# Front block and feed-forward part of a four-layer kernel made one block, with turns, weight splits and code unpacking moved

## The chip, the cores and the metric

The kernel runs on one core of a Trainium2 chip. The metric is the device time of one execution, in microseconds (us); lower is better. Engines are called by their names: TensorE (PE in the profile), VectorE (DVE), ScalarE (ACT), GpSimd (POOL), SyncE (SP, which only issues transfers here).

## What is computed

Four layers, each an attention and a feed-forward part, all added to x (8 x 128 x 512, float32). Only the first layer (L0) is touched by the change:

```python
x = x + _L0_xattn_ref(_layernorm(x), ctx_4096, ...)   # attention over channels, 16 heads, then a small MLP
x = x + _L0_ffn_ref(_layernorm(x), w1, mean_w1, w2, mean_w2, w3, mean_w3)

def _binary_diff_weight(w, base):
    d = w - base
    coeff = jnp.mean(jnp.abs(d))
    return base + coeff * jnp.sign(d)
gate = einsum(hidden, W1); up = einsum(hidden, W3)
h = silu(gate) * up                                    # INTER = 1792
return einsum(h, W2)
```

The last layer's feed-forward part (L3) multiplies with weights that are looked up by 4-bit codes. They depend on no activation, so the kernel unpacks them on VectorE during L0's feed-forward part.

## The kernel before

**Front block** (`channel_attention`, L543). It handles x in 8 samples b of 128 rows, one slot for each. In slot b TensorE makes 16 transposed score products T0 to T15 (`pe_turned`, L353), ScalarE their exponentials (`act_exp`, L434), TensorE denominators (L363) and messages (L370) in four groups h, with the scores of sample b + 1 (`pe_scores`, L332) and the MLP of sample b - 1 (`pe_mlp_x` L382, `pe_mlp_message` L389, `pe_mlp_out` L394) between them; VectorE takes row maxima (L485), and at a slot's start divides by the denominators of the sample before (`dve_normalise`: reciprocal L499, product L504). T(j) waits for exponential j - 2. Each engine has its own program; the order on each is written out by hand, and semaphores join them. Work on an engine waits behind whatever stands ahead of it.

In the last slot (b = 7) there are no next scores. There the feed-forward part is made ready. The mean of |w - base| is summed, `pe_total` and `dve_coefficients` make the three coefficients from it. Each sample k of x is normalised by VectorE (`Ffn.dve_normalise`, L872, called xn(k) here), turned on TensorE (`pe_turn`, L882), copied by ScalarE to a rounded high part (`act_take`, XH, L888), and VectorE subtracts to get the low part (`dve_split`, XLO, L893). x(6) and x(7) become final only when the MLPs of samples 6 and 7 are added (`dve_add`, L508); statistics (L158, L161) and GpSimd's `pool_rstd` (L192 to L195) come between.

**Weights** come in tiles of 128 of the 1792 columns: 14 tiles with W1 and W3 (first = 0), then 14 with W2 (first = 2). For each: SyncE loads RW and RB (`sp_load`, L860) when the WLO two tiles back is done; GpSimd takes the difference (`pool_diff`, L865); ScalarE its sign (`act_sign`, L910); VectorE multiplies by the coefficient and adds (`dve_weights`, L929); ScalarE rounds to the high part WH (`act_high`, L919); VectorE subtracts to get WLO (L932). The front block does this for tile 0 in its last slot, and the difference for tile 1.

**Feed-forward block** (`Ffn.run`, L1000). Tile 0: `pe_gate_up_first` runs 24 matmuls (L944) for samples 0 to 3, then turns x(7), waits for XLO(7), and runs 24 for samples 4 to 7. Tiles 1 to 13: `pe_gate_up`, 48 matmuls each (L957). ScalarE's Silu (L964) and VectorE's `dve_hidden` (L969) take the result. VectorE's order in a tile j is: weights of tile j + 1, unpacking (`dq.dve`), `dve_hidden`. Unpacking: bits in tile 0, the last bits and the codes in tile 1, then 64 units of select and multiply (L1122, L1132, L1135), 6 a tile from tile 2 on. The down part (L989) runs behind all 14 tiles.

A block ends when all engines have reached its end.

Of the kernel before, what the change touches and what calls it, by code (L numbers as in the profile page):

```python
# [26 lines left out]
P = 128  # L27
# [170 lines left out]
def channel_attention(nc, s, t):  # L198
# [344 lines left out]
    with nc.Block() as block:  # L543
        @block.sync
        def _(sp):
# [27 lines left out]
            for p in range(2):  # L573
                ffn.sp_load(sp, 0, 0, p)

        @block.gpsimd
        def _(pool):
# [23 lines left out]
            fe.pool_rstd(pool, NB - 2, 0)  # L601

        @block.tensor
        def _(pe):
# [94 lines left out]
            ffn.pe_turn(pe, 6)  # L699

        @block.scalar
        def _(act):
# [24 lines left out]
            def slot(b, p):  # L727
                for j in range(J):
# [22 lines left out]
            for b in range(NB):  # L751
                slot(b, b % 2)
            ffn.act_take(act, 5)
            for h in range(2):
                act_relu(act, NB - 1, h)
            ffn.act_take(act, 6)

        @block.vector
        def _(dve):
# [22 lines left out]
            def last_slot(b, p):  # L782
# [47 lines left out]
            ffn.dve_normalise(dve, 6)  # L830
            ffn.dve_split(dve, 6)
            dve_add(dve, NB - 1)


class Ffn:
# [89 lines left out]
    def dve_weights(self, dve, first, j, p):  # L925
        s, part, n, v = self.s, self.part, self.step(first, j), self.nc.vector
# [3 lines left out]
        last.then_inc(self.wp_done, 1)  # L930
        dve.wait_ge(self.whi_done, n + 1)
        v.tensor_tensor(part(s.WLO, first, p), part(s.RB, first, p), part(s.WH, first, p).bitcast(F32), ALU.subtract).then_inc(self.wlo_done, 1)  # L932

    def pe_gate_up_first(self, pe):
        s, nc = self.s, self.nc
        pe.wait_ge(self.wlo_done, 1)
        for h in range(2):
            if h:
                self.pe_turn(pe, NB - 1)
                pe.wait_ge(self.xlo_done, NB)  # L940
            for m, ready in enumerate((self.g_ready, self.u_ready)):
                for c in range(DC):
                    for k, (w, x) in enumerate(((s.WH, s.XH), (s.WH, s.XLO), (s.WLO, s.XH))):
                        last = nc.tensor.matmul(s.ps[:, 2 * m + h, :], w[:, 0, m, c * P:(c + 1) * P], x[:, c, 4 * h:4 * h + 4, :].rearrange("p b t -> p (b t)"),  # L944
                                                start=(c == 0 and k == 0), stop=(c == DC - 1 and k == 2))
                if h:
                    last.then_inc(ready, 1)
# [47 lines left out]
    def run(self):  # L995
        nc, s, t, I = self.nc, self.s, self.t, self.I
        fe, ps = s.front, s.ps
        dq = dequantise(nc, s, t)

        with nc.Block() as block:  # L1000
            @block.gpsimd
            def _(pool):
                def diff(first):
                    return lambda j, p: self.pool_diff(pool, first, j, p)
                fe.pool_rstd(pool, NB - 1, 1)
                with pool.Fori(1, PAIRS) as i:
                    for p in range(2):
                        self.pool_diff(pool, 0, 2 * i + p, p)
                slots(pool, diff(2), I)
                for handle in s.retired:  # L1010
# [1536 lines left out]
```

## Time and profile before

| | us |
|---|---|
| median of 3 runs | 893.54 (888.63 to 894.55) |
| profiled execution | 900.17 |
| its span | 898.4 |
| TensorE busy | 829.1 |
| VectorE busy | 584.9 |
| ScalarE busy | 339.6 |
| GpSimd busy | 236.8 |

The span is the time from the first to the last instruction in the profile. A row of a timeline gives start, duration, engine, line, operation and count, and in brackets how long the engine had been idle and what released it. Neighbouring equal instructions are merged to one row, and the ends of matmuls are modelled, so that neighbours overlap. Slot 6 begins at 188.4, slot 7 at 212.5, the feed-forward block at 253.7, and its gate/up tiles end at about 415 us.

### The profile page before, as it was taken

How to read it: one execution, taken by the hardware profiler on the slowest of the kernel's cores; microseconds unless marked ns; L12 is line 12 of the kernel's file. 1: busy time of each engine (PE TensorE's matmuls, PEld its weight loads, DVE VectorE, ACT ScalarE, POOL GpSimd, SP SyncE). 2: the span in 40 equal slices, each digit the busy share in tenths (PEclk: the TensorE clock that was granted, in tenths of full speed). 3: DMA queues.
4: the chain of work that ended last, by engine and by line, in shares of the span. 5: the costliest groups of instructions: out<-in, count | busy, mean ns of one | idle time of the engine just before them, and what ended most of it. 6: DMA issues, size and time to landing. Idle time of an engine off the chain costs nothing. (4 is left out here: it accounts for less than half of the span.)

```text
span 898.4 us, 11629 instructions
## 1 busy us (share of the span) xinstructions
PE 829.1 (92%) x3990; PEld 531.7 (59%) x3990; DVE 584.9 (65%) x1013; ACT 339.6 (38%) x578; POOL 236.8 (26%) x297
## 2 busy tenths in 40 slices
PE   7889999997989999998999898998888999999997
PEld 6634444443367778787888445875655665465444
DVE  3767777667548888884555723687557676766552
ACT  1546666665432222223332233431333333333410
POOL 3445554552012222211221002112212323231221
PEclk8989999998999999999999999999999999999999
DMA  8774444512022222223321670002331011110000
GB/s 209 255 232 162 170 167 167 176 36 94 1 69 79 93 93 94 93 74 120 136 93 47 241 281 1 1 1 51 88 122 36 19 30 48 47 27 22 12 12 24
DMA packets 34167, 83.64 MB, mean 93 GB/s; under 512 B 7170, under 2 KB 13188, under 8 KB 31012
## 3 DMA queue, kind: packets, MB, share of 16 engines
q1 hardware_dynamic: 31216, 79.34, 27.1%
q10 hardware_dynamic: 2900, 3.66, 1.4%
q8 instruction: 28, 0.46, 0.2%
q14 instruction: 23, 0.19, 0.1%
HBM read 65.54 MB, written 2.10 MB: 75 GB/s over the span
## 5 line engine op out<-in xcount | busy, mean ns | idle before, releaser
L485 DVE TENSOR_REDUCE mx<-ps 128x4 f32<-128x512 f32 x128 | 84.3, 686 | 41.2 <-PE ps L332 40.4
L865 POOL TENSOR_TENSOR RW<-RW,RB 128x1024 f32<-128x1024 f32 (+1 forms) x28 | 53.9, 1926 | 177.4 <-DMA RB<-in_base 177.4
L434 ACT ACTIVATE PT<-ps 128x512 f32<-128x512 f32 x128 | 73.6, 597 | 55.7 <-PE ps L353 55.2
L919 ACT ACTIVATE WH<-RB 128x1024 fp32r<-128x1024 f32 (+1 forms) x28 | 23.7, 848 | 146.7 <-DVE RB L929 107.0
L1771 ACT ACTIVATE PT<-ps 128x512 f32<-128x512 f32 x64 | 38.2, 596 | 99.3 <-PE ps L1589 99.2
L353 PE MATMUL ps<-Q,KB 128*128 128x512 f32 x128 | 67.0, 542 | 4.2 <-ACT Q L438 2.3
L332 PE MATMUL ps<-KB,Q 96*128 96x512 f32 x128 | 57.3, 464 | 11.5 <-DVE mx L485 7.0
L957 PE MATMUL ps<-XH,WH 128*128 128x512 f32 x208 | 65.3, 395 | 2.4 <-DVE WLO L932 2.0
L957 PE MATMUL ps<-XLO,WH 128*128 128x512 f32 x208 | 64.2, 390 | 0.0
L957 PE MATMUL ps<-XH,WLO 128*128 128x512 f32 x208 | 64.0, 389 | 0.0
L932 DVE TENSOR_TENSOR WLO<-RB,WH 128x1024 fp32r<-128x1024 f32 (+1 forms) x28 | 32.4, 1159 | 46.9 <-ACT WH L919 46.9
L2023 POOL TENSOR_TENSOR be_var<-be_mv,eps 128x1 f32<-128x1 f32 x40 | 7.9, 197 | 209.0 <-DVE be_mv L1919 208.9
L353 PEld LDWEIGHTS ps<-Q,KB 128*128 128x128 f32 x128 | 24.6, 194 | 52.7 <-ACT PT L434 32.7
L1940 DVE TENSOR_REDUCE mx<-ps 128x4 f32<-128x512 f32 x64 | 41.7, 683 | 13.1 <-PE ps L1566 10.0
L989 PE MATMUL ps<-WH,HH 128*128 128x512 f32 x112 | 45.1, 403 | 2.6 <-DVE HLO L979 2.6
L109 POOL TENSOR_TENSOR SW<-SW,SB 128x3072 f32<-128x3072 f32 x7 | 47.4, 6766 | 0.0
L531 POOL TENSOR_TENSOR KB<-KP,mask 96x512 fp32r<-96x512 f32 x32 | 32.3, 1038 | 53.7 <-PE ps L353 46.2
L957 PEld LDWEIGHTS ps<-XH,WH 128*128 128x128 f32 x208 | 38.2, 188 | 13.9 <-DVE WLO L932 4.1
L929 DVE SCALAR_TENSOR_TENSOR RB<-SG,coeff,RB 128x512 f32<-128x512 bf16 x42 | 43.1, 1053 | 2.7 <-ACT SG L910 2.7
L989 PE MATMUL ps<-WLO,HH 128*128 128x512 f32 x112 | 44.8, 400 | 0.0
L989 PE MATMUL ps<-WH,HLO 128*128 128x512 f32 x112 | 44.8, 400 | 0.0
L957 PEld LDWEIGHTS ps<-XLO,WH 128*128 128x128 f32 x208 | 39.0, 188 | 8.3
(321 smaller groups left out, 1802.0 us busy)
## 6 DMA issues: line engine op xcount, KB each, us to landing
SW<-in_w SPq DMA_DIRECT2D x7, 1536.0 KB, 6.7
SB<-in_base SPq DMA_DIRECT2D x7, 1536.0 KB, 9.9
Q<-QH SPq DMA_DIRECT2D x120, 64.0 KB, 2.0
RW<-in_w SPq DMA_DIRECT2D x14, 512.0 KB, 3.8
RB<-in_base SPq DMA_DIRECT2D x14, 512.0 KB, 4.6
Q<-QL SPq DMA_DIRECT2D x60, 64.0 KB, 2.0
RW<-in_w SPq DMA_DIRECT2D x14, 256.0 KB, 3.0
RB<-in_base SPq DMA_DIRECT2D x14, 256.0 KB, 3.3
```

The source lines that it names most:

```text
L109: nc.gpsimd.tensor_tensor(s.SW[:, p, :, :, :], s.SW[:, p, :, :, :], s.SB[:, p, :, :, :], ALU.subtract).then_inc(diff_done, 1)
L332: nc.tensor.matmul(ps[:, j % 2, :], Q[0:96, p, g, q * P:(q + 1) * P], KB[0:96, p, g, :], start=True, stop=True).then_inc(s_ready, 1)
L353: nc.tensor.matmul(ps[:, 2 + j % 2, :], KB[:, p, g, h * P:(h + 1) * P], Q[:, p, g, :], start=True, stop=True).then_inc(t_ready, 1)
L434: nc.scalar.activation(s.PT[:, j % DEPTH, :], ps[:, 2 + j % 2, :], ACT.Exp, scale=SCALE).then_inc(exp_done, 1)
L485: nc.vector.tensor_reduce(s.mx[:, q, g, 0:HL], ps[:, j % 2, :].rearrange("p (h k) -> p h k", h=HL), AX.X, ALU.max).then_inc(s_taken, 1)
L865: self.nc.gpsimd.tensor_tensor(part(s.RW, first, p), part(s.RW, first, p), part(s.RB, first, p), ALU.subtract).then_inc(self.diff_done, 1)
L929: last = v.scalar_tensor_tensor(s.RB[:, p, m, :], s.SG[:, p, m, :], s.coeff[:, first + m:first + m + 1], s.RB[:, p, m, :], ALU.mult, ALU.add)
L932: v.tensor_tensor(part(s.WLO, first, p), part(s.RB, first, p), part(s.WH, first, p).bitcast(F32), ALU.subtract).then_inc(self.wlo_done, 1)
L957: last = self.nc.tensor.matmul(self.s.ps[:, 4 * p + 2 * m + h, :], w[:, p, m, c * P:(c + 1) * P], x[:, c, 4 * h:4 * h + 4, :].rearrange("p ...
L989: last = self.nc.tensor.matmul(self.s.ps[:, q, :], tokens(h), w[:, p, 0, :], start=(not has_before(j, 1) and k == 0), stop=(not has_after( ...
L1771: nc.scalar.activation(s.PT[:, j, :], ps[:, T_BANK, :], ACT.Exp, scale=16 ** -0.5).then_inc(exp_done, 1)
L1940: nc.vector.tensor_reduce(s.mx[:, q:q + 2, g, :], ps[:, S_BANK + j % 2, :].rearrange("p (q h k) -> p q h k", q=2, h=2), AX.X, ALU.max).the ...
```

## The change

- The front block and the feed-forward block become one block: `Ffn.run` is cut into `program_sp`, `program_pool`, `program_pe`, `program_act` and `program_dve`, which are called at the end of each engine's program in the front block.
- In the last slot TensorE's turns of x(0) to x(4) stand behind T6, T8, T10, T12 and T14 instead of T1, T3, T5, T7 and T9, and `pe_total` at j = 16 instead of 11. ScalarE's takes move along (after exponentials 7 to 15 instead of 2 to 10).
- The turn of x(6) stands ahead of `pe_mlp_out` of sample 7 instead of behind it.
- GpSimd's first two differences wait for XLO(0) to XLO(3).
- `dve_weights` is cut into `dve_multiply` and `dve_low`. For tile 0 the multiply stands behind the statistics of x(6), and WLO behind xn(6), ahead of the split of x(6). ScalarE's sign of tile 0 stands behind the slot, its high part behind the take of x(5).
- In tile 0 of gate/up the turn of x(7) stands behind 12 matmuls instead of 24, and the order is gate and up for samples 0 to 3, then gate and up for 4 to 7.
- The codes are loaded behind the first Silu instead of at the block's start, and all unpacking is a tile later (bits in tile 1, codes in tile 2, units from tile 3 on: 6 in each, 4 in tile 13).

```diff
@@ channel_attention
+            ffn.program_sp(sp)
...
+            pool.wait_ge(ffn.xlo_done, 4)
             for j in range(2):
                 ffn.pool_diff(pool, 0, j, j)
             fe.pool_rstd(pool, NB - 2, 0)
+            ffn.program_pool(pool)
...
                 for h in range(2):
                     pe_mlp_message(pe, b, h)
+                ffn.pe_turn(pe, 6)
                 for h in range(2):
                     pe_mlp_out(pe, b, h)
...
-                        if j in (1, 3, 5, 7, 9):
-                            ffn.pe_turn(pe, j // 2)
-                        elif j == 11:
+                        if j in (6, 8, 10, 12, 14):
+                            ffn.pe_turn(pe, j // 2 - 3)
+                        elif j == 16:
                             ffn.pe_total(pe)
...
             mlp(NB - 1)
-            ffn.pe_turn(pe, 6)
+            ffn.program_pe(pe)
...
-                        if j in (2, 4, 6, 8, 10):
-                            ffn.act_take(act, j // 2 - 1)
-                        elif j == 12:
-                            ffn.act_sign(act, 0, 0, 0)
-                        elif j == 14:
-                            ffn.act_high(act, 0, 0, 0)
+                        if j in (7, 9, 11, 13, 15):
+                            ffn.act_take(act, (j - 7) // 2)
...
+            ffn.act_sign(act, 0, 0, 0)
             ffn.act_take(act, 5)
+            ffn.act_high(act, 0, 0, 0)
             for h in range(2):
                 act_relu(act, NB - 1, h)
             ffn.act_take(act, 6)
+            ffn.program_act(act)
...
                 ffn.dve_coefficients(dve)
-                ffn.dve_weights(dve, 0, 0, 0)
                 dve_add(dve, b - 1)
                 fe.late_moments(dve, NB, res_done)
+                ffn.dve_multiply(dve, 0, 0, 0)
                 ffn.dve_split(dve, 5)
...
             ffn.dve_normalise(dve, 6)
+            ffn.dve_low(dve, 0, 0, 0)
             ffn.dve_split(dve, 6)
             dve_add(dve, NB - 1)
+            ffn.program_dve(dve)
@@ Ffn.pe_gate_up_first
-        for h in range(2):
+        for h, m, ready in ((0, 0, self.g_ready), (0, 1, self.u_ready), (1, 0, self.g_ready), (1, 1, self.u_ready)):
+            if (h, m) == (0, 1):
+                self.pe_turn(pe, NB - 1)
+            elif (h, m) == (1, 0):
+                pe.wait_ge(self.xlo_done, NB)
@@ Ffn.program_act
+        gate(0, 0)
+        s.dq.load(act)
+        for j in range(1, I):
+            gate(j, j % 2)
@@ dequantise
-DQ_FIRST, DQ_EACH = 2, 6
+DQ_FIRST, DQ_EACH = 3, 6
...
-            if j == 0:
+            if j == 1:
...
-            elif j == 1:
+            elif j == 2:
```

## Rows read from the trace of the kernel before

**Rows 1.** The page, busy time of TensorE and its share of the span.
```profile
PE 829.1 (92%) x3990; PEld 531.7 (59%) x3990; DVE 584.9 (65%) x1013; ACT 339.6 (38%) x578; POOL 236.8 (26%) x297
```
**Rows 2.** Timeline of TensorE: start, duration, what, idle before; slot 7 to tile 3.
```profile
212.48 0.50 PE L353 MATMUL ps<-Q,KB 128*128 128x512 f32 x1 [0.24 <-ACT Q L438]
...
217.16 1.12 PE L882 MATMUL ps<-ident,xn 128*128 128x128 f32 x4 [3.09 <-DVE xn L872]
...
241.63 1.06 PE L370 MATMUL ps<-PT,VE 128*32 128x512 f32 x8
...
253.69 0.71 PE L944 MATMUL ps<-XH,WH 128*128 128x512 f32 x1 [2.34 <-PEq L543]
...
260.85 0.60 PE L882 MATMUL ps<-ident,xn 128*128 128x128 f32 x4
...
268.43 0.62 PE L957 MATMUL ps<-XH,WH 128*128 128x512 f32 x2
...
274.32 0.62 PE L957 MATMUL ps<-XLO,WH 128*128 128x512 f32 x2
...
292.67 0.73 PE L957 MATMUL ps<-XH,WH 128*128 128x512 f32 x2 [2.00 <-DVE WLO L932]
```
**Rows 3.** Busy time by stretch, us and instructions; then granted clock, DMA share, GB/s.
```profile
186.00:192.00 6.00, 5.30 (x29) 2.35 (x30) 4.53 (x5) 4.38 (x6) 3.73 (x8) 1.00 0.28 67
212.50:217.00 4.50, 1.57 (x4) 0.65 (x4) 4.39 (x7) 1.19 (x2) 0.25 (x1) 0.91 0.60 243
217.00:226.00 9.00, 7.05 (x21) 5.33 (x22) 4.65 (x6) 3.15 (x6) 5.61 (x5) 0.50 0.00 0
226.00:230.00 4.00, 4.00 (x27) 1.63 (x26) 1.53 (x3) 3.40 (x7) 0.00 (x0) 0.94 0.00 0
254.00:257.00 3.00, 3.00 (x8) 2.32 (x8) 1.18 (x3) 0.00 (x0) 0.82 (x3) 0.50 0.70 210
279.00:290.00 11.00, 10.98 (x49) 8.77 (x48) 10.45 (x21) 0.95 (x2) 2.50 (x1) 1.00 0.27 95
```
**Rows 4.** Timeline of VectorE in the gate/up tiles.
```profile
302.59 1.23 DVE L932 TENSOR_TENSOR WLO<-RB,WH 128x1024 fp32r<-128x1024 f32 x1 [1.13 <-ACT WH L919]
...
313.79 1.23 DVE L932 TENSOR_TENSOR WLO<-RB,WH 128x1024 fp32r<-128x1024 f32 x1 [1.13 <-ACT WH L919]
...
415.42 1.23 DVE L969 TENSOR_TENSOR hidden_weights<-ps,gates_weights 128x1024 f32<-128x1024 f32 x1 [6.56 <-PE ps L957]
```
**Rows 5.** Timeline of TensorE in slot 6.
```profile
188.36 0.50 PE L353 MATMUL ps<-Q,KB 128*128 128x512 f32 x1 [0.24 <-ACT Q L438]
...
210.12 0.23 PE L341 MATMUL ps<-ident_bf,m 128*32 128x128 bf16 x1 [0.37 <-DVE m L491]
...
211.02 1.22 PE L370 MATMUL ps<-PT,VE 128*32 128x512 f32 x8
```
**Rows 6.** Timeline of VectorE in slot 7 and behind it.
```profile
220.46 2.43 DVE L872 TENSOR_SCALAR xn<-X,mean,rstd 128x512 f32<-128x512 f32 x1
...
242.98 1.75 DVE L499 RECIPROCAL rden<-ps 128x256 f32<-128x256 f32 x1
...
253.76 0.69 DVE L158 BATCH_NORM_STATS2 mstats<-X 128x6 f32<-128x512 f32 x1 [0.39 <-PEq L543]
...
255.60 0.55 DVE L872 TENSOR_SCALAR xn<-X,mean,rstd 128x512 f32<-128x512 f32 x1 [0.93 <-POOL rstd L195]
```
**Rows 7.** Timeline of GpSimd: early, in slot 7, in the gate/up tiles.
```profile
55.31 4.03 POOL L531 TENSOR_TENSOR KB<-KP,mask 96x512 fp32r<-96x512 f32 x4 [5.03 <-PE ps L353]
...
217.93 4.68 POOL L865 TENSOR_TENSOR RW<-RW,RB 128x1024 f32<-128x1024 f32 x2
...
309.06 2.40 POOL L865 TENSOR_TENSOR RW<-RW,RB 128x1024 f32<-128x1024 f32 x1 [8.14 <-DMA RB<-in_base]
```
**Rows 8.** Timeline of VectorE in slot 0.
```profile
57.40 0.96 DVE L519 TENSOR_TENSOR bn<-bn,cols 128x2 f32<-128x2 f32 x1
```
**Rows 9.** Timeline of ScalarE behind slot 7.
```profile
248.10 1.64 ACT L444 ACTIVATE H<-ps,bn 128x512 f32<-128x512 f32 x2 [5.76 <-PE ps L389]
```

More of the change, by code:

```diff
@@ L930, in dve_weights, with dve_low @@
         last.then_inc(self.wp_done, 1)
+    def dve_low(self, dve, first, j, p):
+        s, part, n, v = self.s, self.part, self.step(first, j), self.nc.vector
         dve.wait_ge(self.whi_done, n + 1)
@@ L936, in pe_gate_up_first @@
         pe.wait_ge(self.wlo_done, 1)
-        for h in range(2):
-            if h:
[L939 to L947, printed above, removed]
+        for h, m, ready in ((0, 0, self.g_ready), (0, 1, self.u_ready), (1, 0, self.g_ready), (1, 1, self.u_ready)):
[3 more added lines that the diff above has]
+                pe.wait_ge(self.xlo_done, NB)
+            for c in range(DC):
+                for k, (w, x) in enumerate(((s.WH, s.XH), (s.WH, s.XLO), (s.WLO, s.XH))):
+                    last = nc.tensor.matmul(s.ps[:, 2 * m + h, :], w[:, 0, m, c * P:(c + 1) * P], x[:, c, 4 * h:4 * h + 4, :].rearrange("p b t -> p (b t)"),
+                                            start=(c == 0 and k == 0), stop=(c == DC - 1 and k == 2))
+            if h:
+                last.then_inc(ready, 1)
     def pe_gate_up(self, pe, j, p):
@@ new lines, in program_pool, with diff, program_sp @@
+    def program_pool(self, pool):
+        s, I = self.s, self.I
+        def diff(first):
+            return lambda j, p: self.pool_diff(pool, first, j, p)
+        s.front.pool_rstd(pool, NB - 1, 1)
+        with pool.Fori(1, PAIRS) as i:
+            for p in range(2):
+                self.pool_diff(pool, 0, 2 * i + p, p)
+        slots(pool, diff(2), I)
+    def program_sp(self, sp):
+        for first in (0, 2):
+            for p in range(2):
+                if first:
+                    sp.wait_ge(self.wlo_done, self.I + p - 1)
+                    self.sp_load(sp, first, 0, p)
+            with sp.Fori(1, PAIRS) as i:
+                for p in range(2):
+                    sp.wait_ge(self.wlo_done, self.step(first, 2 * i + p) - 1)
+                    self.sp_load(sp, first, i, p)
@@ new lines, in program_pe, with gate_up, program_act, gate @@
+    def program_pe(self, pe):
+        def gate_up(j, p):
+            if has_before(j, 1):
+                self.pe_gate_up(pe, j, p)
+            else:
+                self.pe_gate_up_first(pe)
+        slots(pe, gate_up, self.I)
+        slots(pe, lambda j, p: self.pe_down(pe, j, p), self.I)
+    def program_act(self, act):
+        s, t, I = self.s, self.t, self.I
+        self.act_take(act, NB - 1)
+        def gate(j, p):
+            if has_after(j, 1, I):
+                self.act_weights(act, 0, j + 1, 1 - p)
+            else:
+                self.act_weights(act, 2, 0, 0)
+            self.act_silu(act, j, p)
+        gate(0, 0)
+        s.dq.load(act)
+        for j in range(1, I):
+            gate(j, j % 2)
+        self.act_split_hidden(act, 0, 0)
+        ahead = [[(s.cols1[:, :], t["cols1"]), (s.wq1, t["wq1"])], [(s.wk1, t["wk1"])]]
+        def down(j, p):
+            if has_after(j, 1, I):
+                self.act_weights(act, 2, j + 1, 1 - p)
+                self.act_split_hidden(act, j + 1, 1 - p)
+            if not has_before(j, 2):
+                if j:
+                    act.wait_ge(s.dq_added, DQ_UNITS)
+                for to, of in ahead[j]:
+                    act.dma_start(to, of).then_inc(self.ahead_in, 16)
+        act.wait_ge(self.h_done, I)
+        slots(act, down, I)
+        act.wait_ge(self.ahead_in, 16 * 3)
@@ new lines, in program_dve, with gate, down @@
+    def program_dve(self, dve):
+        s, I = self.s, self.I
+        s.front.late_moments(dve, NB + 1, s.l0_res_done)
+        self.dve_normalise(dve, NB - 1)
+        self.dve_split(dve, NB - 1)
+        def gate(j, p):
+            if has_after(j, 1, I):
+                self.dve_weights(dve, 0, j + 1, 1 - p)
+            else:
+                self.dve_weights(dve, 2, 0, 0)
+            s.dq.dve(dve, j)
+            self.dve_hidden(dve, j, p)
+        for j in range(I):
+            gate(j, j % 2)
+        self.dve_split_hidden(dve, 0, 0)
+        def down(j, p):
+            if has_after(j, 1, I):
+                self.dve_weights(dve, 2, j + 1, 1 - p)
+                self.dve_split_hidden(dve, j + 1, 1 - p)
+        slots(dve, down, I)
+        for b in range(NB):
+            dve.wait_ge(self.out_ready, b + 1)
+            self.nc.vector.tensor_tensor(s.X[:, b, :], s.ps[:, b, :], s.X[:, b, :], ALU.add).then_inc(self.res_done, 1)
```

101 lines of the change are left out of this document (11 added, 90 removed).

## Prediction

> **What bounds the kernel now.** I read the page first: TensorE is busy for 92% of the span [rows 1], so time can be won only where it waits or runs slowly. The change touches 212 to 415 us, so next I read TensorE's timeline there, then busy time and granted clock by stretch, then VectorE's, GpSimd's and SyncE's timelines at the places where TensorE waits.
>
> Three losses stand there. (1) In the last slot (b = 7) TensorE reaches the first turn of x behind T1 (T0 to T15 are `pe_turned`, j = 0 to 15) and waits 3.09 us for VectorE's xn [rows 2]. The granted clock is 1.00 in the stretch read from slot 6, 0.91 from 212.5 to 217, 0.50 from 217 to 226 and 0.94 from 226 to 230 [rows 3]: TensorE fell from 2.4 to 1.2 GHz at about 216.2 us, after the 3.09 us of idleness, and was back at about 226.3 (0.09 x 2 x 4.5 us = 0.8 us low in the one stretch, 0.06 x 2 x 4 us = 0.5 us in the other). (2) Behind the turn of x6 TensorE waits 2.34 us at the block's end, and the first matmuls of the feed-forward part run at 1.2 GHz [rows 2, 3]; the turn of x7 costs another wait: from it (260.85) to the end of the first tile (268.43) stand 7.6 us for 0.6 of turn and 24 matmuls of 0.2265, 1.5 us too many [rows 2]. (3) In the gate/up tiles TensorE works back to back, but a tile should last 48 x 0.2265 us = 10.9 us (26 matmuls from 268.43 to 274.32 us [rows 2]), while VectorE's loop, read from one WLO to the next, takes 11.2 us [rows 4]. The 13 tiles behind the first end at about 415.2, just ahead of the last `dve_hidden` [rows 4]: 146.8 us for 141.3 us of work. Of the 5.5 us between, 2.0 is one wait for WLO at 292.67 us [rows 2], behind the stretch in which VectorE unpacks codes (busy 10.45 of 11 us from 279 to 290 [rows 3], some 8 of them for codes); the rest is some 0.3 us a tile.
>
> **Part 1: the turns of x stand later.** In the new order T2 to T5 follow T1 directly and the message of b = 6 follows T5, as in slot 6, whose first 4 us (T0 at 188.36 [rows 5]) run in that order with few scores among them and keep a clock of 1.00 [rows 3]. By the time T6 is through, past 217.1, xn(0) is ready as it is now [rows 2], and so is each xn behind it. From T0 to its last `pe_messages` slot 6 takes 211.02 - 188.36 = 22.7 us [rows 5]. The new slot 7 has no 16 scores (16 x 0.23 = 3.7 us by the 512-column matmul of rows 2) and no max turn with its wait (some 0.9 us, 210.1 to 211.0 [rows 5]), but 6 turns of 0.55 (3.3 us; the turn row has 0.60 with its pipeline's end [rows 2]) and `pe_total` (0.2): 21.6 us. Before it took 241.63 - 212.48 = 29.15 [rows 2]. TensorE wins 7.6 us: the wait of 3.1, half of the 10 us at 1.2 GHz, and smaller waits, less what the exponentials claim in between.
>
> VectorE must follow. It starts `reciprocal` of b = 7 at 242.98, 1.35 us behind the start of the last messages [rows 6]. The GpSimd differences of tiles 0 and 1 (4.68 us for both [rows 7]) now wait for the fourth XLO, some 5 us before that point, and meet xn(5) and the multiply of tile 0. The row of xn(2) shows what this costs: 2.43 us instead of 0.54, ending just behind the second difference [rows 6, 7]. Early in the kernel, VectorE's L519, issued among four back-to-back GpSimd multiplies (55.31 to 59.34, so a third one to 58.3 [rows 7]), ends at 58.36 and not behind the fourth [rows 8]: VectorE gets in between two. So xn(5) loses up to 2.3 us, which finds room, since the turn of x5 stands behind six denominator and message groups; the multiply (1.42 us when free) follows the second difference, and XLO(5) and the reciprocal come 1.6 us behind the last messages. Gain 7.6 - 0.3 = 7.3 us. Bounds: if xn(5) had to wait for both differences, VectorE would be 2.1 us later (gain 5.2); if nothing collides, 7.6.
>
> The Trainium skill ("SBUF — State Buffer", section on SBUF's two separate sides) says the pair of ports that VectorE and GpSimd share is locked for the whole instruction by whichever starts first, for a VectorE operation in a two-port mode or with two SBUF inputs. The trace agrees with its 2.43 us. By that rule WLO and the multiply, with two SBUF inputs, are exposed as well as xn, and whichever of them meets a difference waits it out: no change of the 7.3 us as long as they stand where I put them, 5.2 if they chain up.
>
> **Part 2: one block, turn of x6 ahead of the outs.** From the reciprocal (242.98) on, in times of the old trace: the last message matmul is through at 248.9; the turn of x6 (0.55) now goes there, while ScalarE does its relus until 249.74 [rows 9]; the outs take 1.8 us: end at 251.2, with xn(6) ready at 247.8 (the reciprocal's 242.98 and 4.8 us). Without a barrier the first 12 gate matmuls follow at once (12 x 0.2265 = 2.7 us, to 253.9), in place of 253.69 and 1.2 GHz; tile 0's WLO, now behind xn(6), is ready at 248.9. VectorE adds x7 at 251.25, statistics 251.9, and xn(7) starts 1.84 us later (253.76 to 255.60 in the old trace [rows 6]), at 253.8, done at 254.3. TensorE waits 0.4 us, turns x7 (0.55), and 36 matmuls take 8.2 us, under which ScalarE's take and VectorE's XLO(7) (1.3 us) hide: end 263.2 instead of 268.43. Gain 5.2 us. Moving `dve_low` behind xn(6) and ahead of XLO(6) costs nothing; its cover is TensorE's wait for messages and relu. SyncE's loads of tile 2 go out at 249 instead of 254, and nothing waits for them.
>
> **Part 3: codes a tile later.** At tile 0 VectorE now has only weights and `dve_hidden`; it issues tile 2's WLO some 6 us before TensorE needs it. Unpacking (no more than those 8 us at either of tiles 1 and 2) leaves WLO 3 and 4 ahead by 4 to 5 us. From tile 3 on, VectorE's 11.2 us against TensorE's 10.9 eats 0.3 us a tile, ten times: 3 us, less than the 4. So VectorE no longer holds TensorE. The four units now left for tile 13 (2.7 us) lie in front of its `dve_hidden`, where VectorE idled 6.56 us before [rows 4]. The load of codes behind the first Silu is awaited only at tile 1. Bounds: 5.5 us (all gone) to 2.0 (only the long wait); the short gaps are only partly put down to VectorE by the trace, so I take 2.0 and rather more than half of the rest: 4.0.
>
> **Sum.** 7.3 + 5.2 + 4.0 = 16.5 us. On the profiled execution: span 898.4 to about 882, with 1.8 us around it (900.17) to 883.7. That execution is 0.7% above the median, 893.54, so the forecast is 893.5 - 16.5 = 877.
>
> **Rivals.**
> (a) GpSimd takes the ports before xn(7). Tile 2's loads go out at 249.0 on the old scale, and a difference starts 5.2 us behind the end of the WLO that releases its load (303.82 to 309.06 [rows 4, 7]): 254.1, against xn(7) at 253.8. The margin is 0.3 us, less than I can tell. If GpSimd wins, xn(7) comes 2.5 us later and TensorE waits 2.9 us, longer than the 2.34 that brought it to 1.2 GHz [rows 2, 3], which costs 1.7 more (24 matmuls took 7.16 us, 253.69 to 260.85, for 5.4 us of work). Gain 16.5 - 2.5 to 4.2: 879.5 to 881.
> (b) The clock falls elsewhere: in the stretch where only T2 to T5 run (0.23 of every 0.5 us), or at the messages of b = 7, where TensorE would wait 1.5 and 1.7 us (now about 0.9 and 1.7, at full clock). Each fall costs 1.7 to 5 us (10 us at 1.2 GHz cost 5). Against it: slot 6 keeps 1.00. 879 to 882; with (a) up to 885.
> (c) VectorE becomes the bound: blocked operations chain up in slot 7 (5.2 instead of 7.3), and its loop holds the gate/up tiles as before (0 instead of 4), as WLO there still meets differences. With one clock fall the gain is 16.5 - 2.1 - 4 - 2 = 8.4 us: 885, inside 1%.
> (d) Slower than before: TensorE stays at 1.2 GHz through slot 7, the tail and the first tile, because short waits are now spread where one long one stood. From 212.5 to the first tile's end it has some 37 us of work at full clock; a microsecond at 1.2 GHz costs half. The sum assumes none at 1.2 GHz; to cancel 16.5 us, 33 us of the 43 must pass there (before, 10 and some 3.4 did [rows 3]); all through it would cost 37 less some 6 of waits that it fills: 31, the time 908. For it speaks only that recovery took until 226; against it, that the clock came back while turns and waits were still mixed [rows 3].
> (e) The barrier does nothing: the wait of 2.34 is then something else. But both TensorE and VectorE name it as block control (L543 [rows 2, 6]).
>
> **How the numbers follow.** Forecast 0.60, own range 873 to 880; (a) 0.18; (b) 0.10; (c) and (e) 0.09; (d) 0.03. Range 872 to 885.5: at the low end all gains whole (7.6 + 5.3 + 5.5 = 18.4, 875.1) and the 3 us by which runs of before differ, at the high end (a) with (b), or (c). 1% (8.9 us, below 884.6) is what a measurement of this kernel can tell from no change: faster 0.86, same 0.11, slower 0.03.
>
> **What would show it.** Slot 7: no wait at the turns, clock 1.00 from 212 to 230, last messages at about 234 and reciprocal at 235.6. Tail: no gap in front of the first gate matmul, a wait below 1 us at the turn of x7; for (a), the difference of tile 2 just ahead of a 2.5 to 3 us xn(7). Tiles: 10.9 us each, no wait on WLO. Wrong would be a clock of 0.5 for more than 4 us anywhere between 212 and 256, or tiles of 11.2 us.

## The result and the profile after

| | before | changed |
|---|---|---|
| median | 895.09 us (20 runs, 888.63 to 901.14) | 888.75 us (20 runs, 883.25 to 892.25) |
| ratio, 95% interval | | 0.9918 (0.9894 to 0.9941) |
| the same two again, later | 897.61 us | 884.95 us, ratio 0.9876 (0.9850 to 0.9903) |
| profiled execution, span | 898.4 | 887.9 |
| TensorE busy | 829.1 | 827.3 |

The change gains 0.8%, on the second occasion 1.2%; the forecast was 1.9% and 877 us. The measured median, 888.75, lies above the range (872 to 885.5).

The page of the changed kernel, busy time, answers to [rows 1]: the work is the same, there is less idle time.

```profile
PE 827.3 (93%) x3990; PEld 532.2 (60%) x3990; DVE 587.9 (66%) x1013; ACT 339.4 (38%) x578; POOL 237.6 (27%) x297
```

Timeline of TensorE in the changed kernel, slot 7 to tile 3 (columns as in [rows 2]):

```profile
212.43 0.50 PE L353 MATMUL ps<-Q,KB 128*128 128x512 f32 x1 [0.24 <-ACT Q L438]
...
217.32 0.60 PE L890 MATMUL ps<-ident,xn 128*128 128x128 f32 x4
...
233.63 1.06 PE L370 MATMUL ps<-PT,VE 128*32 128x512 f32 x8
...
237.24 0.70 PE L389 MATMUL ps<-msg,weff 128*128 128x256 f32 x2 [0.63 <-DVE msg L504]
239.36 2.20 PE L389 MATMUL ps<-msg,weff 128*128 128x256 f32 x6 [1.42 <-DVE msg L504]
...
244.20 0.79 PE L959 MATMUL ps<-XH,WH 128*128 128x512 f32 x1
...
250.03 0.84 PE L890 MATMUL ps<-ident,xn 128*128 128x128 f32 x4 [2.53 <-DVE xn L880]
...
260.32 0.61 PE L972 MATMUL ps<-XH,WH 128*128 128x512 f32 x2
...
293.70 0.72 PE L972 MATMUL ps<-XH,WH 128*128 128x512 f32 x2 [0.57 <-DVE WLO L947]
```

The first turn of x (217.32) has no wait left, where there were 3.09 us. The last messages start 233.63 - 212.43 = 21.2 us behind T0 (21.7 to the last of the eight, the measure used below). The gate matmuls follow the outs at once (244.20), without the 2.34 us. But the turn of x7 waits 2.53 us, and tile 1 starts at 260.32, 47.9 us behind T0; the forecast asks for 43.4 (55.95 less 7.3 and 5.2).

Busy time by stretch, columns as in [rows 3]:

```profile
212.50:217.00 4.50, 3.85 (x13) 2.15 (x13) 4.40 (x8) 3.35 (x6) 0.30 (x1) 1.00 0.58 237
217.00:226.00 9.00, 9.00 (x56) 4.62 (x54) 3.57 (x8) 6.32 (x13) 0.91 (x3) 1.00 0.00 0
238.00:246.00 8.00, 6.64 (x21) 4.59 (x22) 4.72 (x7) 2.15 (x3) 0.00 (x0) 0.79 0.40 131
246.00:254.00 8.00, 5.47 (x20) 4.18 (x19) 5.12 (x6) 1.61 (x3) 3.12 (x4) 0.79 0.00 1
```

The slot keeps 2.4 GHz: 1.00 where [rows 3] has 0.50. Two new stretches at 1.2 GHz stand in the tail. One begins at the messages of b = 7, which TensorE awaits for 0.63 and 1.42 us (their six matmuls last 2.20 us; 1.56 at full clock); it lasts 0.21 x 2 x 8 = 3.4 us. The other begins behind the 2.53 us at the turn of x7, also 3.4 us.

VectorE and GpSimd of the changed kernel. First VectorE:

```profile
228.06 2.71 DVE L880 TENSOR_SCALAR xn<-X,mean,rstd 128x512 f32<-128x512 f32 x1
...
234.98 1.75 DVE L499 RECIPROCAL rden<-ps 128x256 f32<-128x256 f32 x1
...
247.43 2.55 DVE L880 TENSOR_SCALAR xn<-X,mean,rstd 128x512 f32<-128x512 f32 x1 [0.93 <-POOL rstd L195]
...
261.73 3.56 DVE L941 SCALAR_TENSOR_TENSOR RB<-SG,coeff,RB 128x512 f32<-128x512 bf16 x2
...
266.42 1.23 DVE L947 TENSOR_TENSOR WLO<-RB,WH 128x1024 fp32r<-128x1024 f32 x1 [1.13 <-ACT WH L927]
...
272.87 2.50 DVE L1122 SCALAR_TENSOR_TENSOR T<-tq,T 128x64 int32<-128x64 int32 x1
...
279.08 1.23 DVE L947 TENSOR_TENSOR WLO<-RB,WH 128x1024 fp32r<-128x1024 f32 x1 [1.12 <-ACT WH L927]
285.99 2.77 DVE L1128 TENSOR_SCALAR gates_weights<-code 128x2048 bf16<-128x2048 bf16 x1
...
292.34 1.23 DVE L947 TENSOR_TENSOR WLO<-RB,WH 128x1024 fp32r<-128x1024 f32 x1 [1.13 <-ACT WH L927]
...
303.47 1.23 DVE L947 TENSOR_TENSOR WLO<-RB,WH 128x1024 fp32r<-128x1024 f32 x1 [1.12 <-ACT WH L927]
```

Then GpSimd:

```profile
228.13 4.88 POOL L873 TENSOR_TENSOR RW<-RW,RB 128x1024 f32<-128x1024 f32 x2 [10.22 <-DVE XLO L901]
...
247.36 2.34 POOL L873 TENSOR_TENSOR RW<-RW,RB 128x1024 f32<-128x1024 f32 x1
...
261.69 2.40 POOL L873 TENSOR_TENSOR RW<-RW,RB 128x1024 f32<-128x1024 f32 x1 [11.99 <-DMA RB<-in_base]
272.85 2.39 POOL L873 TENSOR_TENSOR RW<-RW,RB 128x1024 f32<-128x1024 f32 x1 [8.77 <-DMA RB<-in_base]
285.29 2.92 POOL L873 TENSOR_TENSOR RW<-RW,RB 128x1024 f32<-128x1024 f32 x1 [10.05 <-DMA RB<-in_base]
```

Each long VectorE row has a difference beside it. xn(5) (2.71 instead of 0.54) meets the first of a pair; xn(7) starts 0.07 us behind the difference of tile 2, which needs no wait of its own: its load is there already, and it follows `pool_rstd` directly. The multiply at 261.73, the last bits operation (0.28 us when free) and the select of codes (0.69 when free) are caught too. WLO comes 13.3 us after the one before at 292.34, then every 11.1 us, against 10.9 of TensorE: the loop of [rows 4].

### The profile page after: what moved, and what is told of

Read it like the earlier page. It is cut to its first block and busy times, and to the rows that moved or that the text cites. A ratio compares the mean times of both kernels' runs of the same rounds, so it can differ in the third digit from the quotient of the medians.

```text
span 887.9 us, 11593 instructions
## 1 busy us (share of the span) xinstructions
PE 827.3 (93%) x3990; PEld 532.2 (60%) x3990; DVE 587.9 (66%) x1013; ACT 339.4 (38%) x578; POOL 237.6 (27%) x297
## 5 line engine op out<-in xcount | busy, mean ns | idle before, releaser
L972 PEld LDWEIGHTS ps<-XH,WLO 128*128 128x128 f32 x208 | 39.0, 188 | 8.3
```

The costliest lines, as they stand in the source:

```text
L972: last = self.nc.tensor.matmul(self.s.ps[:, 4 * p + 2 * m + h, :], w[:, p, m, c * P:(c + 1) * P], x[:, c, 4 * h:4 * h + 4, :].rearrange("p ...
```

## The experiments

The last messages (the last `pe_messages` matmul of slot 7), the start of tile 1 and the 13 tiles (first to last start) are read from TensorE's timeline of each run's profiled execution. "T0 to tiles" is what parts 1 and 2 together shorten. The last column is how long TensorE's granted clock stood at 1.2 GHz between 200 and 262 us. Everything but the ratio comes from one execution of each kernel, so a fall of the clock in that one execution is in them.

| run | ratio to before, interval | T0 to last messages | T0 to tiles | 13 tiles | us at 1.2 GHz, 200 to 262 |
|---|---|---|---|---|---|
| before | | 29.6 | 55.9 | 146.5 | 13.7 |
| before_again | 1.0010 (0.9983 to 1.0036) | 26.4 | 51.1 | 146.2 | 0 |
| before_third | one run | 29.6 | 55.9 | 145.3 | 13.7 |
| changed | 0.9918 (0.9894 to 0.9941) | 21.7 | 47.9 | 143.7 | 6.8 |
| after_again | 0.9876 (0.9850 to 0.9903) | 21.7 | 42.6 | 143.3 | 0 |
| after_third | one run | 21.7 | 47.9 | 144.7 | 6.8 |
| slot_alone | 0.9932 (0.9909 to 0.9955) | 21.7 | 47.8 | 147.1 | 3.4 |
| turns_back | 0.9925 (0.9897 to 0.9954) | 24.7 | 50.9 | 142.3 | 6.8 |
| codes_back | 0.9958 (0.9935 to 0.9982) | 21.7 | 47.9 | 148.7 | 6.8 |
| two_blocks | 0.9861 (0.9836 to 0.9885) | 21.7 | 44.9 | 144.0 | 3.4 |
| diff_behind_xn7 | 0.9864 (0.9839 to 0.9889) | 21.7 | 44.3 | 143.1 | 3.4 |
| filled | 0.9868 (0.9845 to 0.9891) | 21.7 | 42.8 | 142.1 | 0 |
| both | 0.9872 (0.9836 to 0.9909) | 21.7 | 42.8 | 142.9 | 0 |
| tiny_diff | 0.9796 (0.9769 to 0.9824) | 21.7 | 42.6 | 141.2 | 0 |
| halved | 0.9831 (0.9807 to 0.9854) | 21.7 | 45.3 | 141.5 | 3.4 |
| halved_and_both | 0.9825 (0.9794 to 0.9855) | 21.7 | 42.8 | 141.5 | 0 |
| before_filled | 0.9968 (0.9946 to 0.9990) | 26.4 | 52.6 | 146.1 | 3.4 |
| before_halved | 0.9956 (0.9934 to 0.9979) | 29.1 | 55.2 | 143.8 | 13.7 |

### The same kernels again

No edit.

> The changed kernel once more, for a second profiled execution. Theory A (the losses in the tail are the same in every execution): xn(7) again takes about 2.5 us behind the difference of tile 2, the clock is again at 1.2 GHz in parts of 238 to 254 us, the first 48-matmul tile starts at 260.3, and the time is 0.992 of before. Rival B (where the clock falls is chance): xn(7) is blocked again, but the starts of the first 48-matmul tile differ by 1 us or more between the two executions.

> The changed kernel, a third profiled execution. The falls of the clock at the message of b = 7 stand in 7 of the 9 profiles with the new slot that have no filling matmuls. If it falls here, the outs end about 44 us behind... that is, 1.7 us later than the 30.1 us behind T0 that the second profile shows, and xn(7) then loses against the difference of tile 2 (2.5 us); if it does not fall, xn(7) takes 0.55 us and the first 48-matmul tile starts 42.7 us behind T0.

> The kernel before once more, for a second profiled execution. Theory A (what the change removes is there in every execution): TensorE's clock is again at 1.2 GHz from 217 to 226 us, and the first 48-matmul tile starts at 268.4 within 0.5 us. Theory C (part of it was chance in the one execution that the prediction was made from): the clock falls later, for less time or not at all, the first 48-matmul tile starts up to 5 us earlier, and the span is below 898 by as much.

> The kernel before, a third profiled execution, to see how much of the 13.7 us at 1.2 GHz between 212 and 262 us in the first one is the rule (the second had none). Theory C: somewhere between 0 and 14 us low, and the start of the first 48-matmul tile behind T0 of the last slot lies at 251.2 us plus half of the time that was low, less T0's own share. Theory A: about 13 us low again, and the second execution was the exception.

The falls of the clock aren't fixed to the program. In after_again none came; TensorE's and VectorE's rows there, then GpSimd's:

```profile
246.35 0.66 PE L890 MATMUL ps<-ident,xn 128*128 128x128 f32 x4 [0.50 <-DVE xn L880]
```

```profile
245.75 0.55 DVE L880 TENSOR_SCALAR xn<-X,mean,rstd 128x512 f32<-128x512 f32 x1 [0.93 <-POOL rstd L195]
```

```profile
246.23 2.40 POOL L873 TENSOR_TENSOR RW<-RW,RB 128x1024 f32<-128x1024 f32 x1 [0.52 <-DMA RB<-in_base]
```

T0 to tiles is 42.6 us, where 43.4 was forecast: the path was worked out rightly for this execution. The outs end 1.7 us earlier without the fall, so `pool_rstd` is done 0.5 us before the load of tile 2 has landed, and xn(7) gets in. In after_third it is as in the first profile (6.8 us at 1.2 GHz, xn(7) 2.55 us, wait 2.54).

The kernel before has both kinds too. Busy time by stretch of before_again:

```profile
217.00:226.00 9.00, 7.55 (x44) 3.96 (x43) 5.74 (x9) 6.75 (x13) 4.65 (x2) 1.00 0.00 0
```

The same 3.09 us of waiting stood ahead, and yet the clock is 1.00, where [rows 3] has 0.50. T0 to tiles is 4.8 us shorter for it. The mean granted clock of every run gives a rough idea of how common this is; it counts the falls of the whole span, and not of this stretch alone. Over the 83 later executions of the kernel before it is 0.981, over the 27 of the changed kernel 0.984. Of those 83, 39 had a clock under 0.98 and took 899.9 us in the mean, 11 were above 0.9865 and took 894.5. The execution on which the forecast was built (900.17 us, clock 0.979) belongs to the first group.

### The slot alone

The kernel before, with two blocks and the codes in the old tiles, and of the change only this:

- the turns of x(0) to x(4) behind T6 to T14, the takes along with them, `pe_total` at j = 16;
- `pool.wait_ge(ffn.xlo_done, 4)` ahead of the first two differences;
- tile 0's sign, high part, multiply and WLO where the changed kernel has them.

> The kernel before with only the edits of the last slot (turns and pe_total later, differences behind the fourth XLO, sign and multiply later, WLO behind xn(6)); two blocks, turn of x6 behind the outs, codes in the old tiles. Theory A: reciprocal of b = 7 at 235.0 to 235.6 instead of 242.98, and all of that 7.5 us stays to the end of the block: 7 us below before. Theory C: 3 to 5 us below before in the medians, since the kernel before loses the clock for less time in most executions. Rival (the tail takes it back): slot 8 us shorter, block end less than 5 earlier.

The slot does all it did in the changed kernel (21.7 us), and is worth 0.68% alone. The messages of b = 7 show the fall here too, without a single edit of the tail:

```profile
239.01 2.59 PE L389 MATMUL ps<-msg,weff 128*128 128x256 f32 x6 [1.42 <-DVE msg L504]
```

### The turns put back

```diff
-                        if j in (6, 8, 10, 12, 14):
-                            ffn.pe_turn(pe, j // 2 - 3)
+                        if j in (1, 3, 5, 7, 9):
+                            ffn.pe_turn(pe, j // 2)
 (and the takes; pe_total at j = 11)
```

> The changed kernel with the turns, the takes and pe_total back behind T1 to T9 (the differences still wait for the fourth XLO). Theory A: the wait of 3.1 us at the first turn is back, with 10 us at 1.2 GHz behind it; 7 us slower than the changed kernel. Theory C: the wait is back in every execution, the low clock not in all; 3 to 5 us slower than the changed kernel. xn(2) takes 0.55 us, since no difference runs there now, and this alone is worth 2 us of the slot.

TensorE, then VectorE's xn(2) of this run, then the stretch 217 to 226:

```profile
218.01 0.66 PE L890 MATMUL ps<-ident,xn 128*128 128x128 f32 x4 [3.10 <-DVE xn L880]
```

```profile
220.66 0.54 DVE L880 TENSOR_SCALAR xn<-X,mean,rstd 128x512 f32<-128x512 f32 x1
```

```profile
217.00:226.00 9.00, 7.29 (x43) 4.00 (x43) 4.82 (x10) 6.00 (x12) 1.21 (x3) 1.00 0.00 0
```

The wait is back and costs 24.7 - 21.7 = 3.0 us. The clock did not fall in the slot of this execution. Against before_again, whose clock kept up there too, 1.7 us are still won (26.4 to 24.7). In before_again the two differences hold xn(2) and xn(3), and TensorE waits for them:

```profile
218.65 0.79 DVE L872 TENSOR_SCALAR xn<-X,mean,rstd 128x512 f32<-128x512 f32 x1
...
220.12 1.82 DVE L872 TENSOR_SCALAR xn<-X,mean,rstd 128x512 f32<-128x512 f32 x1
```

In turns_back both take 0.54 us. But ScalarE's sign and high part of tile 0 stand behind the slot here too, and a wait of 0.46 us for an exponential is gone with them. So 3.0 us of the slot are the turns' place, 1.7 the differences' and ScalarE's together (no run parts these two), and 3.2 (29.6 - 26.4) the clock, where it would have fallen. In time the run comes out at 0.9925, against 0.9918 and 0.9876 of the changed kernel.

### The clock held in the kernel before

```diff
                         if j in (1, 3, 5, 7, 9):
+                            for k in range(12 if j == 1 else 0):
+                                nc.tensor.matmul(ps[:, 6, :], KB[:, p, k % 4, 0:P], Q[:, p, k % 4, :], start=True, stop=True)
                             ffn.pe_turn(pe, j // 2)
```

> The kernel before, with 12 matmuls more of 128x512, whose result nobody reads, in TensorE's wait for the first turn of x in the last slot. Theory C (there the clock falls in some executions and not in others): in the profiled execution the clock stays at 1.00 in the slot and it takes 26 to 27 us from T0 to the start of the last messages, as in the second profile of before, against 29.6 in the first; in the medians the time is below before by the share of executions with a fall times 3.5 us, so 1 to 3 us. Theory A (a fall in every execution): 3.5 to 5 us below before. If falls are rare: the same as before.

TensorE in this run, the added matmuls and the turn:

```profile
213.21 2.92 PE L659 MATMUL ps<-Q,KB 128*128 128x512 f32 x12
216.47 0.66 PE L884 MATMUL ps<-ident,xn 128*128 128x128 f32 x4 [0.34 <-DVE xn L874]
```

0.9968 (0.9946 to 0.9990), some 2.9 us (0.9 to 4.9): that agrees with what the fall costs (3.2), less the executions in which it doesn't come. None of its 12 runs has a mean clock under 0.983, where 39 of before's 83 are under 0.98. The clock part of the loss in the slot is real, but smaller and less sure than the profile that the forecast used made it look.

### The difference behind xn(7), the messages filled, and both

```diff
@@ program_pool (diff_behind_xn7, both)
         s.front.pool_rstd(pool, NB - 1, 1)
+        pool.wait_ge(s.front.xn_ready, NB)
@@ mlp(7) (filled, both)
+                pe.wait_ge(res_done, NB - 1)
+                fill(pe, 6)          # 6 matmuls of 128x512 on XH, result unused
                 (first half of message h = 0)
+                fill(pe, 6)
                 (second half, message h = 1)
```

> The changed kernel, with GpSimd's difference of tile 2 made to wait until xn(7) is done. Theory A (the lock of the shared ports holds xn(7)): xn(7) takes 0.55 us instead of 2.55, TensorE waits 0.5 us instead of 2.53 at the turn of x7, the clock stays at 2.4 GHz there, and the first 48-matmul tile starts 3 to 4 us earlier, at about 256.7; time 3.5 us below the changed kernel. Rival B (VectorE's loop in the gate/up tiles takes it back): the tile starts earlier but the down part starts less than 1 us earlier.

> The changed kernel with 12 matmuls more, whose result nobody reads, in TensorE's two waits for the message of b = 7 (6 of 128x512 in front of each half). Theory A (TensorE's clock falls in these waits): the granted clock stays at 1.00 from 234 to 246 us, the outs end 1 us earlier, xn(7) is still held by the difference, and the time falls by 1 us, or by 2.5 if the clock now also survives the wait for xn(7). Rival B (the clock is not what costs there): nothing changes, or the fillers push the message back and it is slower by some tenths.

> Both edits together: the difference of tile 2 behind xn(7), and the 12 filling matmuls. Theory A: the tail takes the 20.2 us of the prediction from the reciprocal of b = 7 to the first 48-matmul tile, against 25.3 in the changed kernel, so that the tile starts at about 255.2 and the time is 5 us below the changed kernel, 12 below before. Rival B (the loop of VectorE holds the tiles): the start moves by 5 but the end of the gate/up tiles by 2 or less.

In diff_behind_xn7 the clock fell at the messages, and xn(7) was free all the same. TensorE, then GpSimd:

```profile
248.08 0.66 PE L890 MATMUL ps<-ident,xn 128*128 128x128 f32 x4 [0.49 <-DVE xn L880]
```

```profile
248.29 2.41 POOL L873 TENSOR_TENSOR RW<-RW,RB 128x1024 f32<-128x1024 f32 x1 [0.85 <-DVE xn L880]
```

T0 to tiles is 44.3 against 47.9 with the race lost and 42.6 with no fall. So of the 5.3 us between the two kinds of execution 1.7 are the fall at the messages, and 3.6 the blocked xn(7) with the second fall behind its wait (2.0 of wait, 1.6 of clock). With the fillers the clock is 1.00 through the tail and xn(7) is free. Busy time by stretch of filled:

```profile
238.00:246.00 8.00, 7.50 (x35) 5.35 (x34) 4.20 (x7) 2.40 (x4) 2.32 (x4) 1.00 0.40 132
```

In time all three came out like the changed kernel beside them (0.9864, 0.9868 and 0.9872 against 0.9876). Of the changed kernel's six executions there, five took under 887 us, less than either of those whose profile shows the race lost (889.65 and 887.79). If they mostly ran as after_again did, there was little to win; that isn't shown, since only one of the six has a profile. The experiment shows the mechanism by its traces, not by its medians.

### Two blocks again

```diff
-            ffn.program_pe(pe)        # and the four others
+    with nc.Block() as block:         # program_* in a block of their own
```

> The changed kernel with its feed-forward programs in a block of their own again, everything else as changed. It prices the boundary alone. Theory: TensorE's first gate matmul starts 1.5 to 2.5 us behind the last out instead of at once; xn(7) is only 0.4 to 0.9 us later, and GpSimd's difference of tile 2, whose load now goes out behind the boundary, can't meet it. The first 48-matmul tile starts 1 to 3 us later than without falls of the clock (255.1), the tiles take 144 to 146, 2 to 4 us above the changed kernel. Rival (the block is worth nothing beyond the turn of x6): within 1 us of the changed kernel.

TensorE's wait at the boundary, and GpSimd's difference of tile 2:

```profile
245.00 0.47 PE L975 MATMUL ps<-XH,WH 128*128 128x512 f32 x1 [1.12 <-PEq L543]
```

```profile
250.75 2.97 POOL L889 TENSOR_TENSOR RW<-RW,RB 128x1024 f32<-128x1024 f32 x1 [3.88 <-DMA RB<-in_base]
```

One block instead of two, the edit that names the change, is worth nothing measurable: 0.9861 against 0.9876, intervals over each other. The boundary costs 1.12 us of TensorE, but it also holds the load and so the difference of tile 2 back to 250.75, far behind xn(7). In executions with the fall at the messages this is better than one block: T0 to tiles is 44.9, against 47.9. slot_alone, with the same fall and both blocks, but with the turns of x6 and x7 in their old places, takes 47.8. So the two moved turns are worth 2.9 us here, and making one block of two gives 3.0 back.

### The codes put back

```diff
-DQ_FIRST, DQ_EACH = 3, 6
+DQ_FIRST, DQ_EACH = 2, 6
-            if j == 1:
+            if j == 0:
-            elif j == 2:
+            elif j == 1:
```

> The changed kernel with the codes unpacked in tiles 0 and 1 and the units from tile 2 on, as before. Theory A (part 3 is worth 2.7 to 3.5 us, as the change from 146.7 to 144.0 or 143.3 us for the 13 tiles shows): the 13 tiles take 146.5 us again, with a wait of 2 us for WLO at the third or fourth tile, and the time is 2.5 to 3.5 us above the changed kernel. Rival (the gain there came from the earlier start of VectorE in one block, not from the codes): the tiles stay at 144.

VectorE and TensorE of this run:

```profile
261.93 1.96 DVE L1119 TENSOR_SCALAR T<-qw 128x64 int32<-128x64 int32 x1 [5.58 <-DMA lut<-in_lut]
```

```profile
274.32 0.84 PE L972 MATMUL ps<-XH,WH 128*128 128x512 f32 x2 [2.68 <-DVE WLO L947]
```

The tiles last 148.7 us, 4.8 more than in the changed kernel's three profiles (143.9 in the mean), and 2.7 more than in the kernel before. Some 1.7 of the 4.8 are a fall of the clock behind the wait of 2.68 us, with a granted clock of 0.66 from 274 to 279:

```profile
274.00:279.00 5.00, 4.68 (x14) 3.72 (x15) 4.49 (x17) 0.78 (x1) 0.00 (x0) 0.66 0.59 210
```

In time the run gives back half of the gain or more: 0.9958, against 0.9918 and 0.9876. The difference to before is the load: it now goes out behind the first Silu, and VectorE, which wants the codes at once, waits 5.58 us. The two edits of part 3 belong together.

### The port pair released: tiny differences, and halved ones

```diff
@@ pool_diff, first == 0 (tiny_diff: 16 of 512 columns; the weights of the others aren't the reference's)
+        small = lambda tile: part(tile, first, p)[:, :, 0:16] if first == 0 else part(tile, first, p)
+        ...                       # the difference is taken of small(...)
@@ pool_diff, first == 0 (halved, halved_and_both, before_halved)
+            for m in range(2):
+                last = self.nc.gpsimd.tensor_tensor(s.RW[:, p, m, :], s.RW[:, p, m, :], s.RB[:, p, m, :], ALU.subtract)
```

> The changed kernel, where GpSimd's difference of each gate/up tile covers 16 of 512 columns, so that the weights of the other columns are not as the reference has them. Theory (the lock of the shared ports makes VectorE the bound in the tiles): VectorE's loop from one WLO to the next falls from 11.1 to TensorE's 10.9 or it waits for TensorE, xn(5) and xn(7) take 0.55, the 13 tiles take 141.3 to 141.8 us instead of 143.2 to 143.8, and the time is 2 to 3 us below the changed kernel, 5 where the profiled one lost the race of xn(7). Rival (ScalarE's high part or the weight loads make the gap): the tiles stay at 143.

> The changed kernel with each difference of the gate/up tiles as two instructions of 128x512 instead of one of 128x1024. Theory: a VectorE operation that meets one waits for 1.2 us at most and gets in between the two, so that the multiply and xn(5) lose about 1 us less each, and the 13 tiles take 142 to 142.5 us; 1 us below the changed kernel. Rival: VectorE's next operation waits for the second half all the same, and nothing changes.

> The changed kernel with the differences in halves, the difference of tile 2 behind xn(7), and the 12 filling matmuls. If the gains add: no low clock from 212 to 262 us, first 48-matmul tile 42.7 us behind T0, tiles 141.5 us, time 1 to 2 us below the halved kernel alone (0.9831 of before), so 0.981. If halving had already removed what the other two are for: the same as the halved kernel.

> The kernel before with the differences in halves and nothing else. Theory (VectorE blocked by the difference bounds the tiles before the change too): xn(2) in the last slot takes about 1.2 us less, the 13 tiles take 143 to 144.5 us instead of 146.4 with the 2 us wait behind the unpacking tile still there in part, 3 us below before. Rival (without the codes a tile later the halves bring nothing): within 1 us of before.

With hardly any GpSimd work the multiplies of weights are free. VectorE's group over 255 to 420 us, in tiny_diff and then in the changed kernel:

```profile
L942 DVE SCALAR_TENSOR_TENSOR RB<-SG,coeff,RB 128x512 f32<-128x512 bf16 x30 | 21.3, 744 | 0.0
```

```profile
L941 DVE SCALAR_TENSOR_TENSOR RB<-SG,coeff,RB 128x512 f32<-128x512 bf16 x28 | 33.3, 1223 | 0.0
```

The tiles last 141.2 us, what TensorE's matmuls need, and in tiles 3 to 10 VectorE waits 0.7 to 1.4 us for TensorE at `dve_hidden`, where in the changed kernel's first profile it waits for none. So what kept the tiles at 143.9 is GpSimd's hold on VectorE, about 2 x (1.223 - 0.744) = 1.0 us a tile. Halving each difference, with all the work kept, gives nearly the same, 141.5. VectorE of halved:

```profile
229.13 1.62 DVE L885 TENSOR_SCALAR xn<-X,mean,rstd 128x512 f32<-128x512 f32 x1
...
262.74 1.22 DVE L952 TENSOR_TENSOR WLO<-RB,WH 128x1024 fp32r<-128x1024 f32 x1 [1.13 <-ACT WH L932]
...
276.40 1.23 DVE L952 TENSOR_TENSOR WLO<-RB,WH 128x1024 fp32r<-128x1024 f32 x1 [1.13 <-ACT WH L932]
...
283.31 1.66 DVE L1133 TENSOR_SCALAR gates_weights<-code 128x2048 bf16<-128x2048 bf16 x1
...
288.55 1.22 DVE L952 TENSOR_TENSOR WLO<-RB,WH 128x1024 fp32r<-128x1024 f32 x1 [1.13 <-ACT WH L932]
```

An operation caught waits for one half, not the whole: xn(5) 1.62 instead of 2.71, the select 1.66 instead of 2.77. WLO of tile 4 comes 12.1 us after the one before it where it was 13.3. That of tile 3 comes 13.7 us after its own where it was 12.7, for in the bits three operations are caught now, each by about one half. What decides is WLO of tile 2 (262.74): neither its multiply nor itself is held, and it ends 5.2 us behind the start of tile 1, against 7.3 in the changed kernel's first profile (multiply 3.56) and 6.5 in after_again (WLO 2.57). From tile 4 on the loop is 11.1 us as ever, but it starts with enough in hand (WLO of tile 4 ends 31.0 us behind the start of tile 1, against 33.2; TensorE wants it at 3 x 10.9 = 32.6), and the 0.2 us a tile use it up only near the end. The fall at the messages came in this execution and xn(7) lost its race, but it took 1.47 us, the wait was 1.46 instead of 2.53, and no second fall followed. The time is 0.9831 of before, 0.9825 with the fillers and the moved difference: the lowest here that compute the reference, though their intervals still touch the changed kernel's on its second occasion. Halving helps the kernel before little (0.9956): its tiles shorten to 143.8, and the slot's and the tail's losses stay.

## Why the prediction was wrong

The direction was right; the size was not: 16.5 us forecast, 6.3 between the medians of the first measurement, 12.7 between those of the second (897.61 and 884.95). The means of the same two occasions are 7.4 us (895.4 and 888.0) and 11.3 us (896.9 and 885.7) apart. Over all executions of either kernel they are 897.4 (103) and 887.5 us (27), but 20 of the 27 are of the first occasion, where the kernel before took less than later on (897.9), so these 9.9 us mix the occasions. By its own steps:

**Part 1, forecast 7.3.** Held against the profile on which it was built: 29.15 to 21.2 us in its own measure (first of the last messages; forecast 21.6), the clock 1.00 through the slot, no wait at the turns, the reciprocal at 234.98 (forecast 235.6). xn(5) was blocked 2.2 us and found room, as worked out. But 3.2 us of it were a fall of the clock that before_again doesn't have. With two of three profiles of before showing the fall, the mean gain is 6.9. The prediction read the fall (216.2) as coming after the 3.09 us of idleness; it came within them, as the turn that ends them starts at 217.16 [rows 2].

**Part 2, forecast 5.2: the step that failed.** It took the tail to be free of falls ("the sum assumes none at 1.2 GHz") and xn(7) to start ahead of the difference. From the last messages to tile 1 the kernel before needs 26.3, 24.7 and 26.3 us, the changed one 26.2, 20.9 and 26.2. A gain of 1.3 in the mean; of 3.8 where no fall comes in either, of nothing where it comes in both. The barrier did go, as both engines' rows had said, and two_blocks shows what it was worth: nothing in time, for in executions with a fall it gave back the 3.0 us that the moved turns had won. In place of the gain came rivals (a) and (b) together, and not as two independent mishaps: the fall at the messages delays the outs by 1.7 us, this puts `pool_rstd` behind the landing of the load, the difference follows it without a gap, and xn(7) loses the ports; the wait that this makes brings the second fall (in all four profiles with a wait of 2.5 us there). The five profiles with the fall at the messages in which nothing else holds the difference back all lose the race (the changed kernel twice, turns_back, codes_back, halved); after_again and filled, without the fall, win it. Both mechanisms, and the margin of 0.3 us, stood in the prediction, at chances of 0.18 and 0.10. The two together were priced too (up to 885), but without a chance of their own, and it was not seen that the one brings on the other.

The Trainium skill ("SBUF — State Buffer", section on SBUF's two separate sides) says that whichever engine starts first keeps the shared ports for the whole instruction; the trace agrees: xn(7) starts 0.07 us late and ends 0.28 us behind the difference.

**Part 3, forecast 4.0.** 146.0 us in the mean of before's three profiles, 143.9 in the changed kernel's: 2.1. The step "leaves WLO 3 and 4 ahead by 4 to 5 us" was mis-sized. The 8 us of unpacking were right: 7.8 and 8.5 in the first profile, with the blocked last bits (+2.2) and select (+2.1) in them. But with them VectorE's way from one WLO to the next is 12.7 and 13.3 us against TensorE's 10.9, so the two tiles use up 4.2 us of the lead. And the lead was not 6 us to begin with: the multiply of tile 2 was held by 2.1, and its WLO ended 3.6 us ahead of TensorE (4.4 in after_again). WLO of tile 4 (292.34 + 1.23) so comes 33.2 us behind the start of tile 1, 0.6 too late, which is the wait of 0.57 at 293.70, and then VectorE's 11.1 us holds TensorE's 10.9 as before. Rival (c) is so half true.

**The sum.** The forecast compared an execution of before that had falls (13.7 us at 1.2 GHz in this stretch) with one of the changed kernel that had none. Like against like it is 8.0 us (55.9 to 47.9) or 8.5 (51.1 to 42.6) for parts 1 and 2; only the mixed pair (55.9 to 42.6) reaches the 12.5. With 2.1 for the tiles that makes 10 to 11, and the three pairs of profiled spans differ by 10.5, 9.8 and 11.7 us. In the first pair, the one that the forecast was about, the three parts gave 8.0, 0.1 and 2.8 us, where 7.3, 5.2 and 4.0 were forecast. So of the 16.5 some 4 us are the mixed pair and 1.9 the tiles. The second occasion (11.3 between the means) fits this; that the first lies lower (7.4, and 6.3 between the medians) no trace explains. And a gain read off a slow execution (900.17) was taken from a median of three (893.54), where 20 runs of the same kernel give 895.09.

**What stays open.** Why the clock falls at the messages in most executions with the slot changed (8 of 10 without fillers: slot_alone, turns_back, codes_back, two_blocks, halved, diff_behind_xn7 and two of three of the changed kernel, but not the third, nor tiny_diff) and in none of before's three (before_halved shows it) was not settled: the waits there, 0.63 and 1.42 us, are the same. Nor does turns_back say how often the wait of 3.10 us brings the fall in that order; it is one execution.

## What to carry to other kernels

Profile a kernel more than once before pricing a stretch at the low clock: a fall can come in one execution of a program and stay away in the next, and only like executions may be set against each other. When a barrier goes, list what it had been holding back (here a transfer and the GpSimd difference that it releases) and who meets it. Where GpSimd's tensor operations run beside a VectorE loop that is nearly the bound, cut them in two: the work is the same, and each collision costs about half, though more of them can happen.

## What the runs showed that was not expected

- The granted clock falls or stays with the same program and the same waits: 3.09 us of idleness came with a fall in two executions of before and with none in a third; waits of 0.63 and 1.42 us came with one in 8 of 10 profiles with the new slot, and with none in after_again and tiny_diff. Matmuls put into these two waits kept 1.00 in all three executions that had them there.
- Small VectorE operations are held as long as large ones: a 128x64 int32 operation of 0.28 us took 2.50, a bf16 select of 0.69 us took 2.77, each beside a difference of 2.4 to 2.9.
- TensorE at a block boundary waited 2.34 us in the kernel before and 1.12 in two_blocks, where its engines arrive differently; the wait's size is not a constant of the boundary.
